# Attention and gated feed-forward on eight cores: output projection by token tiles, norms from row sums and centred squares, residual add on VectorE

**Trace summary.** One profiled execution on the slowest core, in us unless ns is written; L12 is line 12 of the kernel. 1 busy time (PEld: TensorE's weight loads), 2 busy tenths in 40 slices (PEclk: granted clock), 3 DMA queues, 4 the chain that ended last, 5 costly groups with the idle time before them and its releaser, 6 DMA issues.

```text
span 2255.9 us, 37664 instructions; the slowest of 8 cores (2232.2 to 2255.9 us)
## 1 busy us (share of the span) xinstructions
PE 1939.0 (86%) x13456; PEld 884.3 (39%) x13456; DVE 1579.7 (70%) x3082; ACT 1202.0 (53%) x1453; POOL 673.5 (30%) x740
## 2 busy tenths in 40 slices
PE   2724898998989899998989899898999899898937
PEld 1312344443434344443434344343434344343413
DVE  2422877677677877678777767768777777878554
ACT  2420572847545383746636284755736275674833
POOL 0332506033151604214150603315160421515020
PEclk9856999999999999999999999999999999999978
DMA  9897466656658665655766765675666666575331
GB/s 225 288 305 198 140 161 185 165 161 172 196 142 185 187 162 157 184 172 152 198 173 164 189 161 160 171 197 143 167 192 165 165 173 180 155 188 150 110 93 65
DMA packets 302754, 388.96 MB, mean 172 GB/s; under 512 B 215792, under 2 KB 215920, under 8 KB 298992
## 3 DMA queue, kind: packets, MB, share of 16 engines
q1 hardware_dynamic: 285296, 323.64, 53.4%
q10 hardware_dynamic: 17280, 62.92, 9.0%
HBM read 292.11 MB, written 44.04 MB: 149 GB/s over the span
## 4 chain that ended last, share of the span: by engine, by line
PE 50%; ACT 14%; DMA 10%; POOL 10%; DVE 9%; issue 3%; SPq 3%; ACTq 0%; DVEq 0%; POOLq 0%
PE pj L608 10%; PE pj L631 9%; PE pj L652 6%; ACT P L986 6%; POOL yb L1169 5%; PE av L563 5%; PE pj L584 5%; ACT oa L1042 4%; DMA h2T<-ht 4%; PE sA L517 3%; PE sA L483 2%; PE sB L483 2%; PE sA L545 2%; PE sB L545 2%; DVE P L789 2%
## 5 line engine op out<-in xcount | busy, mean ns | idle before, releaser
L986 ACT ACTIVATE P<-sA,small 128x1024 bf16<-128x1024 f32 (+2 forms) x304 | 312.1, 1027 | 149.3 <-PE sA L545 142.5
L1135 POOL TENSOR_TENSOR small<-small 128x1 f32<-128x1 f32 x128 | 80.6, 633 | 1025.2 <-DVE small L738 1025.2
L986 ACT ACTIVATE P<-sB,small 128x1024 bf16<-128x1024 f32 (+1 forms) x304 | 326.3, 1073 | 0.8 <-PE sB L545 0.7
L584 PE MATMUL pj<-xk,ring 128*128 128x512 bf16 x1024 | 250.1, 385 | 44.3 <-DVE xk L864 40.8
L608 PE MATMUL pj<-ring,xr 128*128 128x512 bf16 x1024 | 253.8, 380 | 11.4 <-DVE xr L864 10.8
L815 DVE TENSOR_TENSOR P<-P,tri 128x1536 bf16<-128x1536 bf16 (+3 forms) x256 | 162.0, 633 | 140.5 <-ACT P L986 139.5
L517 PE MATMUL sB<-hfm,ring 128*128 128x512 bf16 x960 | 230.4, 396 | 34.6 <-DVE P L789 34.6
L563 PE MATMUL av<-vx,P 128*128 128x65 bf16 x4480 | 181.9, 195 | 89.5 <-DVE P L815 89.2
L1013 ACT ACTIVATE yb<-yb,small 128x1024 f32<-128x1024 f32 x64 | 75.9, 1233 | 332.6 <-POOL small L1147 332.6
L631 PE MATMUL pj<-res,kact 128*128 128x512 bf16 x1024 | 251.8, 380 | 0.0
L1042 ACT ACTIVATE oa<-h2T,small 128x512 f32<-128x512 bf16 x256 | 178.4, 732 | 125.1 <-DMA h2T<-ht 124.2
(11 more groups left out here) (81 smaller groups left out, 2881.2 us busy)
## 6 DMA issues: line engine op xcount, KB each, us to landing
xs<-x SPq DMA_DIRECT2D x94, 512.0 KB, 4.9
ring<-wk_bf SPq DMA_DIRECT2D x64, 512.0 KB, 6.3
ring<-wr_bf SPq DMA_DIRECT2D x64, 512.0 KB, 5.4
out<-yb SPq DMA_DIRECT2D x64, 512.0 KB, 4.9
ring<-wk_bf ACTq DMA_DIRECT2D x60, 512.0 KB, 6.6
oa<-x SPq DMA_DIRECT2D x34, 512.0 KB, 8.5
ring<-wv_bf SPq DMA_DIRECT2D x30, 512.0 KB, 6.6
ring<-wq_bf SPq DMA_DIRECT2D x30, 512.0 KB, 7.5
```

What stands on the lines that cost most here:

```text
L584: m = e.matmul(pj[dk % 2][:, :], t[:, o:o + 128], xk[:, BS * ci:BS * (ci + 1)], start=ci == 0, stop=ci == 7)
L986: e.activation(out=view(buf, BS * s + qlo, [[2560, 2], [1, BS - qlo]]), in_=view(sS[i % 2], qlo, [[BS, 2], [1, BS - qlo]]), func=AF.Exp, s ...
```

**Timings so far.**

| | profiled execution |
|---|---|
| its own time | 2258.64 us |
| span of the slowest core (core 6) | 2255.9 us |
| spans of the eight cores | 2232.2 to 2255.9 us |
| PE busy | 1939.0 us (86%) |
| DVE busy | 1579.7 us (70%) |
| ACT busy | 1202.0 us (53%) |
| POOL busy | 673.5 us (30%) |
| longest wait of PE at L584 for DVE at L864 | 29.9 us, of 40.8 us in 16 waits |
| one pow on POOL, 128x1 (L1135) | 633 ns |
| one ACT scaling, 128x1024 f32 (L1013) | 1233 ns |

**Task.**

```python
h = layernorm(x)                                   # no scale, no shift, eps 1e-5
q, k, v = rope(h @ Wq.T + bq), rope(h @ Wk.T + bk), h @ Wv.T + bv
a = banded_attention(q, k, v, window=512) @ Wo.T + bo
x = x + layernorm(a)
h2 = layernorm(x)
prev = shift_by_one_token(h2)
xr = mu_r * h2 + (1 - mu_r) * prev
xk = mu_k * h2 + (1 - mu_k) * prev
f = sigmoid(xr @ W_r.T) * (square(relu(xk @ W_k.T)) @ W_v.T)
out = x + layernorm(f)
```

**Modification.** The output projection's groups go token tile by token tile, both feature halves after each other. The bias add and the add of x are now one VectorE instruction each that also sums its rows; GpSimd turns the sum into minus the mean over 32, ScalarE squares the centred rows with a sum over each row (its other output goes to `kact`, unused there), and GpSimd makes scale and shift of one tile at a time, no longer of pairs. The norms of `w` and `y` so take no bn_stats. The first transpose of `h2T` is issued before the third load of rotary tables. The norms of x and f stay as they are.

```diff
             load_cs(it + 1, 2)
+            if att:
+                put_h2(it, 0)
             load_cs(it + 1, 3)
             if att:
-                for tj in range(4):
+                for tj in range(1, 4):
                     put_h2(it, tj)
         for tj in range(4):
...
         def wo_group(it, j):
-            hh, tj = j // 4, j % 4
+            hh, tj = j % 2, j // 2
...
-        def stats_w(it, tj):
-            e.wait_ge(v_we, n_wo(it, 4 + tj))
-            stats("w", it, tj, y[tj])
-
-        def stats_y(it, tj):
-            e.wait_ge(g_y, n_t(it, tj))
-            stats("y", it, tj, y[tj])
+        def add_x(it, tj):
+            stt, mv, rs, nm = lns["y", tj]
+            if tj < 2:
+                e.wait_ge(d_x[tj], n_x(it, tj, True))
+            else:
+                e.wait_ge(d_x0[tj % 2], 16 * (it + 2))
+            src = xs[tj] if tj < 2 else oa[tj % 2]
+            e.scalar_tensor_tensor(y[tj], y[tj], 1.0, src[:, :], ALU.mult, ALU.add, accum_out=stt[:, 0:1])._wait_ge(
+                a_on, n_t(it, tj)).then_inc(v_y, 1)
...
         def wo_bias(it, j):
-            hh, tj = j // 4, j % 4
+            hh, tj = j % 2, j // 2
+            stt, mv, rs, nm = lns["w", tj]
             if hh == 0:
                 if it > 0:
                     e.wait_ge(d_yo[tj], 16 * it)
@@ -847,8 +849,9 @@
                     e.wait_ge(a_cast, 12)
             if it == 0 and tj == 0:
                 e.wait_ge(v_bob, hh + 1)
-            e.tensor_tensor(y[tj][:, BS * hh:BS * (hh + 1)], pj[j % 2][:, :], bob[:, BS * hh:BS * (hh + 1)],
-                            ALU.add)._wait_ge(m_wo, n_wo(it, j)).then_inc(v_we, 1)
+            e.scalar_tensor_tensor(y[tj][:, BS * hh:BS * (hh + 1)], pj[j % 2][:, :], 1.0, bob[:, BS * hh:BS * (hh + 1)],
+                                   ALU.mult, ALU.add, accum_out=stt[:, hh:hh + 1])._wait_ge(
+                m_wo, n_wo(it, j)).then_inc(v_we, 1)
...
-                for j in range(8):
+                for j in range(5):
                     wo_bias(it, j)
-                    if j >= 4:
-                        stats_w(it, j - 4)
+                add_x(it, 0)
+                wo_bias(it, 5)
+                wo_bias(it, 6)
+                add_x(it, 1)
+                wo_bias(it, 7)
             rope(it + 1, 0, 1)
             if att:
-                stats_y(it, 0)
-                stats_y(it, 1)
+                add_x(it, 2)
             rope(it + 1, 1, 0)
             if att:
-                stats_y(it, 2)
-                stats_y(it, 3)
+                add_x(it, 3)
             rope(it + 1, 1, 1)
...
+        JUNK = [("w", 0), ("w", 1), ("y", 0), ("w", 2), ("y", 1), ("w", 3), ("y", 2), ("y", 3)]
+
+        def square_sum(k, it, tj):
+
+            stt, mv, rs, nm = lns[k, tj]
+            if k == "w" and tj == 0:
+                if it > 0:
+                    e.wait_ge(m_f, n_8(it - 1, 7))
+                else:
+                    e.wait_ge(d_wlt[0], 16 * 4)
+                    e.wait_ge(d_wlt[1], 16 * 4)
+            o = D * (JUNK.index((k, tj)) % 4)
+            e.activation(out=kact[:, o:o + D], in_=y[tj], func=AF.Square, scale=1.0 / 32, bias=mv[:, 0:1],
+                         accum_out=mv[:, 1:2])._wait_ge(g_mn[k], n_t(it, tj)).then_inc(a_sq[k], 1)
...
             load_weights(e, at(it, "v3"))
-            if att:
+            load_weights(e, at(it, "q0"))
+            if att:
+                square_sum("w", it, 0)
                 norm_w(it, 0)
+                square_sum("w", it, 1)
                 norm_w(it, 1)
-            load_weights(e, at(it, "q0"))
-            if att:
+                square_sum("y", it, 0)
+                square_sum("w", it, 2)
+                norm_y(it, 0)
                 norm_w(it, 2)
+                square_sum("y", it, 1)
+            load_weights(e, at(it, "k0"))
+            if att:
+                square_sum("w", it, 3)
+                norm_y(it, 1)
                 norm_w(it, 3)
-                norm_y(it, 0)
-                norm_y(it, 1)
-            load_weights(e, at(it, "k0"))
             load_weights(e, at(it, "q1"))
             if att:
+                square_sum("y", it, 2)
+                square_sum("y", it, 3)
                 norm_y(it, 2)
+            load_weights(e, at(it, "k1"))
+            if att:
                 norm_y(it, 3)
-            load_weights(e, at(it, "k1"))
             load_weights(e, at(it, "q2"))
...
-        def rstd_pair(k, b, i):
-
-            var, rs = lnp[k, i]
-            n = n_p(b, 2 * i)
-            e.tensor_tensor(rs, var, mhalf2, ALU.pow)._wait_ge(v_ve[k], n_t(b, 2 * i + 1)).then_inc(g_rs[k], 1)
-            for t in range(2):
-                stt, mv, r1, n1 = lns[k, 2 * i + t]
-                o = e.tensor_scalar(n1[:, :], mv[:, 0:1], r1[:, :], -1.0, ALU.mult, ALU.mult)._wait_ge(g_rs[k], n)
-            o.then_inc(g_nm[k], 1)
-
-        def rope_sum(it, p, wi):
+        def mean(k, it, tj):
+
+            stt, mv, rs, nm = lns[k, tj]
+            if k == "w":
+                e.tensor_scalar(mv[:, 0:1], stt[:, 0:1], stt[:, 1:2], -1.0 / (32 * D), ALU.add, ALU.mult)._wait_ge(
+                    v_we, n_wo(it, 2 * tj + 1)).then_inc(g_mn[k], 1)
+            else:
+                e.tensor_scalar(mv[:, 0:1], stt[:, 0:1], -1.0 / (32 * D), None, ALU.mult)._wait_ge(
+                    v_y, n_t(it, tj)).then_inc(g_mn[k], 1)
+
+        def scales(k, it, tj):
+
+            stt, mv, rs, nm = lns[k, tj]
+            e.tensor_scalar(mv[:, 1:2], mv[:, 1:2], EPS, None, ALU.add)._wait_ge(
+                a_sq[k], n_t(it, tj)).then_inc(g_ve[k], 1)
+            e.tensor_tensor(rs[:, :], mv[:, 1:2], mhalf, ALU.pow)._wait_ge(g_ve[k], n_t(it, tj)).then_inc(g_rs[k], 1)
+            e.tensor_scalar(nm[:, :], mv[:, 0:1], rs[:, :], 32.0, ALU.mult, ALU.mult)._wait_ge(
+                g_rs[k], n_t(it, tj)).then_inc(g_nm[k], 1)
+
+        def rope_sum(it, p, wi, parts=(0, 1)):
...
-            for q2 in range(2):
+            for q2 in parts:
...
-        def add_x(it, tj):
-            if tj < 2:
-                e.wait_ge(d_x[tj], n_x(it, tj, True))
-            else:
-                e.wait_ge(d_x0[tj % 2], 16 * (it + 2))
-            src = xs[tj] if tj < 2 else oa[tj % 2]
-            e.tensor_tensor(y[tj], y[tj], src[:, :], ALU.add)._wait_ge(a_on, n_t(it, tj)).then_inc(g_y, 1)
...
             if att:
-                rstd_pair("w", it, 0)
-                add_x(it, 0)
-                rstd_pair("w", it, 1)
-                add_x(it, 1)
-                add_x(it, 2)
-                rstd_pair("y", it, 0)
-                add_x(it, 3)
+                mean("w", it, 0)
+                scales("w", it, 0)
+                mean("w", it, 1)
+                scales("w", it, 1)
+                mean("y", it, 0)
+                mean("w", it, 2)
+                scales("y", it, 0)
+                mean("y", it, 1)
+                scales("w", it, 2)
+                mean("w", it, 3)
+                scales("y", it, 1)
+                scales("w", it, 3)
             rope_sum(it + 1, 0, 1)
             if att:
-                rstd_pair("y", it, 1)
-            for p in range(1, 4):
+                mean("y", it, 2)
+                scales("y", it, 2)
+                mean("y", it, 3)
+            rope_sum(it + 1, 1, 0, (0,))
+            if att:
+                scales("y", it, 3)
+            rope_sum(it + 1, 1, 0, (1,))
+            rope_sum(it + 1, 1, 1)
+            for p in range(2, 4):
                 rope_sum(it + 1, p, 0)
                 rope_sum(it + 1, p, 1)
```

More of the change, by code:

```diff
@@ L87, in build_core @@
     omr, omk, neg4, mhalf = small[:, 0:8], small[:, 8:16], small[:, 16:17], small[:, 17:18]
-    mhalf2 = view(small, 17, [[0, 2]])
     rc = [small[:, 18 + 4 * i:22 + 4 * i] for i in range(2)]
-    lns, lnp = {}, {}
+    lns = {}
     for k in range(4):
@@ L97, in build_core @@
                                  small[:, o + 56 + i:o + 57 + i], small[:, o + 60 + i:o + 61 + i])
-        for i in range(2):
-            lnp["xwyf"[k], i] = (view(small, o + 49 + 4 * i, [[2, 2]]), small[:, o + 56 + 2 * i:o + 58 + 2 * i])
     ps = lambda name, cols: st.enter_context(nc.psum_tensor(name, [128, cols], F32))
@@ L115, in build_core @@
     v_hx, v_mix = sem("v_hx"), sem("v_mix")
-    v_st = {k: sem("v_st_" + k) for k in "xwyf"}
-    v_mv = {k: sem("v_mv_" + k) for k in "xwyf"}
-    v_ve = {k: sem("v_ve_" + k) for k in "xwyf"}
+    v_st = {k: sem("v_st_" + k) for k in "xf"}
+    v_mv = {k: sem("v_mv_" + k) for k in "xf"}
+    v_ve = {k: sem("v_ve_" + k) for k in "xf"}
+    v_y = sem("v_y")
     a_cast, a_v, a_exp, a_tanh, a_rel = sem("a_cast"), sem("a_v"), sem("a_exp"), sem("a_tanh"), sem("a_rel")
     a_on, a_hy, a_fn, a_u = sem("a_on"), sem("a_hy"), sem("a_fn"), sem("a_u")
+    a_sq = {k: sem("a_sq_" + k) for k in "wy"}
     g_rs = {k: sem("g_rs_" + k) for k in "xwyf"}
     g_nm = {k: sem("g_nm_" + k) for k in "wyf"}
-    g_rope, g_y, g_col, g_cast = sem("g_rope"), sem("g_y"), sem("g_col"), sem("g_cast")
```

(35 more changed lines are left out.)

**Forecast.** It took TensorE, nearly full in the projection stage, to lose time to order, with the next attention stage starting late. 4 us in each of 15 rounds (60), plus 6, less 5: 2256 less 61 is 2195 us, between 2160 and 2238.

**After the run.** Faster: a run takes 1.8% less time than it did.

The kernel after takes 2215.76 us (median of four runs, 2210.74 to 2219.33) against 2255.97 us before (median of four): the ratio is 0.9821, with a 95% interval of 0.9805 to 0.9837, or 40 us less, 1.8%. The experiments were measured in three groups, each with the kernel before beside it (medians 2262.18, 2263.97 and 2255.5 us), so their ratios compare better than their microseconds.

A forecast was written before the change was run, and what follows sets the result against it.

The forecast's parts named there:

- the tile order as a source: Output projection: going by token tiles was to start the GpSimd chain about 5 us earlier, though GpSimd's sum hardly falls.
- 4 us for each of 15 rounds: Projection stage into next attention stage: 3 us of TensorE waits and 1 us of exponential's later start, 60 us in all.
- TensorE's two waits of 1.74 and 2.31 us: Projection stage: TensorE waits for rotary work on VectorE, behind statistics and, through buffers GpSimd must empty, adds of x.
- 1 us that GpSimd would keep: Projection stage: about 1 us of TensorE's two waits was to remain because of the GpSimd chain, leaving 3 us gained.
- 1 us for the earlier exponential: Start of next attention stage: 1 us per round from the exponential's later start; part of the rest is time counted again.
- The term of 3 us: Projection stage: TensorE's two rotary waits, less about 1 us the GpSimd chain keeps, counted as 3 us per round.
- 1.4 us for a tile: GpSimd's norm work: eight single chains of about 1.4 us replace its four pairs.
- about 11 us per round of removed bn_stats: VectorE: sixteen bn_stats removed per round, near 0.69 us each, about 11 us.
- The last block: End of the kernel, where the chain stands alone with 29.9 us of waiting: some 6 us more gain.
- The way to slower, 2300 us: GpSimd-ScalarE fixed order: rotary sums 3 us later per round lengthen TensorE's wait, about 2300 us; over 2% slower, chance 0.07.
- The 5 us taken off for waits elsewhere: Whole kernel: 5 us subtracted from the forecast gain for waits that come up elsewhere.

**Why the prediction was right in its direction and too high in its gain.**

The measured cause of the gain is the order of the output projection. With the groups put token tile by token tile and nothing else changed, the old kernel took 0.9836 of its time (0.9816 to 0.9856); with the whole change, 0.9821 (0.9805 to 0.9837). With the whole change but the groups in the old order it took 1.0177. The last tile of y is normed 3.2 us earlier in a round after the change, the last rotary product on VectorE ends 1.4 us earlier, ScalarE starts the next attention stage's first work 2.6 us earlier (49.7 against 52.3 us from the start of a round), and a round is 2.26 us shorter.

- **What bounds the kernel: right.** The prediction said that TensorE, busy 41.95 of 46 us in the projection stage, loses its time to order: it waits for rotary work, and ScalarE sits waiting for the transposed tiles before it starts the next stage. Both chains are there after the change. On the slowest core the chain of work that ended last passes through the transposes in 5 of 15 rounds and through the rotary work in the others. With the last transpose done twice and the rotary work untouched, a round was 2.05 us longer, the chain passed through the transposes in 12 of 15 rounds, and the kernel took 0.9974 of the time before.
- **The direction, and the tile order as a source: right.** It forecast 2195 us, in a range of 2160 to 2238 us, where 2215.76 us was measured. It gave a gain of over 2% a chance of 0.64 and a time within 2% one of 0.29; the measured gain, 1.8%, is of the second kind.
- **The step that failed: 4 us for each of 15 rounds.** It took TensorE's two waits of 1.74 and 2.31 us, less 1 us that GpSimd would keep, so 3 us, and 1 us for the earlier exponential. A round fell by 2.26 us. The term of 3 us was the one mis-sized: the two waits, 4.05 us, became one of 2.53 us, so 1.5 us went. GpSimd kept 2.53 us and not 1, in part because it does the mean of y of tile 2 behind two rotary sums: ready at 1249.3, started at 1254.16. With this mean put one place earlier the wait fell to 1.54 us, a round by another 1.57 us, and the kernel took 0.9743 of the time before (0.9701 to 0.9785), 2201.32 us. That is nearly the 1.74 us missing per round (4 less 2.26), but it is a further change, and that it is the same time was not shown.
- **Why it was mis-sized.** The sum took GpSimd's small steps as short work, 1.4 us for a tile, and gave their places in its fixed order 1 us in all. And it added waits of one engine, while a round is as long as the later of two chains. With bn_stats put back the transposes ended as early as in the kernel after (the next stage's first work at 49.6 us) and the rotary chain 4.5 us later, and a round grew by 3.66 us. With two rotary sums put ahead of the last norms, TensorE's wait moved from the last Q group to the last K group, the last norm came 2.5 us later, and the kernel took 0.9932 where it had taken 0.9821.
- **A wait that it did not see.** In the kernel before, the third norm of a round also waits for one of the two tiles of `ht` to be transposed, 80.9 us in 15 rounds. The order alone leaves this wait (78.1 us), and the whole change has none of it; there the back and forth between GpSimd and ScalarE takes its place. The order alone makes a round 2.47 us shorter, no less than the whole change.
- **bn_stats off VectorE: no gain beside the order.** The prediction named about 11 us per round of removed bn_stats but did not add them to its sum, and rightly: VectorE's busy time fell by 108 us, and the ratios with the order alone and with the whole change lie in each other's intervals. The removed work pays for the adds: with bn_stats back and the adds of x still on VectorE, its stage was 44.73 us busy of 52 and the kernel took 1.0114 of the time before.
- **The last block: a little high.** 6 us were expected where the chain stands alone; TensorE's longest wait there fell from 29.9 to 25.6 us, by 4.3 us.
- **The way to slower, 2300 us, by GpSimd and ScalarE going back and forth ahead of the rotary sums: not with this order.** With the groups back in feature-half order and all else kept it came about: 2302.29 and 2304.27 us, with the rotary chain 3.6 us later in a round than before the change.

The 5 us taken off for waits elsewhere have no single place in the traces. The first transpose of `h2T`, which is issued earlier, and the new places of ScalarE's weight loads were not tried by themselves. Why the slowest core gained more (38.2 us in the profiled runs) than the mean of six cores (33.4 us) was not tried.

**What to carry to other kernels.**

When rounds follow each other on engines with fixed orders, find the events without which the next round can't start (here the landing of the last transposed tile and the last rotary sums) and size a change by how much earlier the last of them comes; count over many rounds which of them it is, as one round shows only one. Produce results in the order in which a chain of small steps can take them up, as one finished tile every two groups hides a chain that four tiles finished together leave open. After such a change, look in each queue for a short instruction that is ready but stands behind long ones: 0.23 us of work moved by one place gave 1.57 us per round.

**What the runs showed of the hardware.**

- **VectorE and GpSimd held each other up.** The VectorE add of x, 128x1024 f32 with both inputs in SBUF, takes 1.22 us alone. Begun at 1253.04 while a rotary sum ran on GpSimd, it took 2.24 us, and GpSimd's next small instruction took 1.21 us in place of 0.23, until the add had ended; over the kernel the adds of tiles 2 and 3 average 1692 ns, those of tiles 0 and 1 1223 ns. Where the add came first (the kernel with the mean moved), it took 1.22 us and the two rotary sums 3.51 in place of 2.50 us. The trace agrees with the Trainium skill, "SBUF — State Buffer", section "SBUF: two separate sides": a VectorE instruction with two SBUF inputs and a GpSimd instruction that reads SBUF can't hold the pair of ports that they share at the same time; the one that starts first has it for its whole length.
- **A sum over rows is nearly free, but not quite.** It added a read of 83 ns on VectorE and 187 ns on ScalarE as an instruction of its own. The Trainium skill, "VectorE: DVE Perf Modes", section "Two Vector instructions with no wait between them", says that an operation with an accumulator output is two instructions; the trace of VectorE agrees.
- **Transposes of one tile landed after 3.2 us for `hfm<-ht` and 7.0 us for `h2T<-ht`** (medians from issue to landing; `hfm` holds the transposed input of the Q, K and V products). While the latter run, two weight loads and other transposes are under way. Where the last transpose into `h2T` was done twice, the second one, issued when the first had landed, landed after 3.0 us (median of 16 on core 1), with the same tile and destination. So the 7.0 us are not the tile's own; which of the transfers around it makes them was not tried. A plain copy of the same 256 KB in the last transpose's place took 8.4 us, no less than the transpose.
